# A two-layer graph kernel: a gather ring of 37 slots for 26, with part of x kept in DRAM

### Which function is being tuned?

```python
h = jnp.maximum(_layernorm(x), 0.0)
x = x + _L0_gnn_ref(h, adj, W, a1, a2, W1, b1, ..., W4, b4)
h = jnp.maximum(_layernorm(x), 0.0)
x = x + _L1_gnn_ref(h, adj, pairs, Wq, bq, Wk, bk)

# layer 0: attention over the neighbours (8 heads of 64), then an MLP of four layers
Wh = jnp.einsum('nf,hfd->hnd', x, W)
e = leaky_relu(e_src[:, :, None] + e_dst[:, None, :], 0.2)
att = softmax(jnp.where(adj[None] > 0, e, -9e15), axis=-1)
h = elu(jnp.einsum('hnm,hmd->hnd', att, Wh))
out = relu(relu(relu(enc @ W1.T + b1) @ W2.T + b2) @ W3.T + b3) @ W4.T + b4

# layer 1: scores only for the pairs that are edges ("hits"), 0 for other edges
scores = zeros.at[:, sub, obj].set((q * k).sum(-1) / sqrt(64))
attn = softmax(where(mask, -inf, scores.at[:, di, di].set(1e-07)), axis=2)
return (attn.sum(axis=0) / HEADS) @ inst_feature
```

### What was edited?

The ring has 37 slots. To make room, `x_all` has 20 tiles: x2 of tiles 0 to 11 is stored to a DRAM tensor once it is made, tiles 20 to 31 take its place (t % 20), and in layer 1 it is fetched back. Layer 1 goes through the tiles in the order 12, 13, ..., 31, 0, ..., 11. The loads of x for the first layer norm go through four rows of `x_all`. The waits of the first round of the ring are by buffer of the search, and by `class_ready` beyond the fourth. `ranks(1)` on VectorE stands ahead of `exponents(1)`.

```diff
-RING = 26
+XS = 20
+AWAY = TILES - XS
+SEQ = tuple((j + AWAY) % TILES for j in range(TILES))
+BSEQ = tuple(SEQ[j] // QUAD for j in range(0, TILES, QUAD))
+RING = 37
...
-RING1, AFTER1 = ring_plan([caps(s) for s in range(TILES)])
+RING1, AFTER1 = ring_plan([caps(s) for s in SEQ])
+AFTER0 = [max(after, s - GSEMS) for s, after in enumerate(AFTER0)]
+AFTER1 = [max(after, s - GSEMS) for s, after in enumerate(AFTER1)]
+FIRST_ROUND = [s for s in range(1, TILES) if RING0[s] == 0][0]
...
-        x_all = sb("x_all", [P, TILES, D])
+        x_all = sb("x_all", [P, XS, D])
...
+        def x_row(t):
+            return x_all[:, t % XS, :]
...
@@ sync engine: stores of x2
+            for s in range(AWAY):
+                sp.wait_ge(x2_ready, s + 1)
+                if s >= BUFS:
+                    sp.wait_ge(x2_stored[s % BUFS], 16 * (FRONT_USES + s // BUFS))
+                sp.dma_start(x2_rows[s], x_row(s)).then_inc(x2_stored[s % BUFS], 16)
...
@@ sync engine: loads of the scores, and fetches of x2
-            for b in range(QUADS):
-                if b > 0:
-                    sp.wait_ge(score_used, b)
-                t = b * QUAD % GT
-                sp.dma_start(score_in[:], score_groups[b * QUAD // GT][:, t:t + QUAD, :, :]).then_inc(score_in_sem, 16)
+            def fetch_x2(t):
+                j = SEQ.index(t + XS)
+                sp.wait_ge(out_ready, j + 1)
+                sp.wait_ge(own_made, j + 1)
+                if t >= BUFS:
+                    sp.wait_ge(x2_back[t % BUFS], 16 * (FRONT_USES + t // BUFS))
+                sp.dma_start(x_row(t), x2_rows[t]).then_inc(x2_back[t % BUFS], 16)
...
+            fetched = 0
+            for n in range(QUADS):
+                load_scores(n)
+                while fetched < AWAY and SEQ.index(fetched + XS) < n * QUAD + 1:
+                    fetch_x2(fetched)
+                    fetched += 1
...
@@ gather(s), GpSimd
-                    if AFTER0[s] < 0:
-                        pool.wait_ge(adj_searched, TILES - BUFS + 1 + ((at + k + 1) * ROW - 1) // (SEG * SEGP))
+                    if s < FIRST_ROUND:
+                        buffer = ((at + k + 1) * ROW - 1) // (SEG * SEGP)
+                        if buffer < BUFS:
+                            pool.wait_ge(adj_searched, TILES - BUFS + 1 + buffer)
+                        else:
+                            pool.wait_ge(class_ready, GROUPS)
...
+                if s >= XS:
+                    pool.wait_ge(x2_stored[(s - XS) % BUFS], 16 * (FRONT_USES + (s - XS) // BUFS + 1))
+                    pool.wait_ge(h2_made, s - XS + 1)
                 if s >= GT:
                     gather_x(s, gath_in[s % GSEMS])
...
@@ vector engine, layer 0
                     scale(i)
+                if i == 0:
+                    ranks(1)
                 if i + 1 < TILES:
                     exponents(i + 1)
...
-                if i == 0:
-                    ranks(1)
...
@@ vector engine, output(t)
-                link(v.tensor_tensor(bank[t % 4][:], bank[t % 4][:], x_all[:, t, :], ALU.add))
+                if SEQ[t] < AWAY:
+                    dve.wait_ge(x2_back[SEQ[t] % BUFS], 16 * (FRONT_USES + SEQ[t] // BUFS + 1))
+                link(v.tensor_tensor(bank[t % 4][:], bank[t % 4][:], x_row(SEQ[t]), ALU.add))
```

More of the change, by code:

```diff
@@ L68, in gathered, with gathered_late @@
     return sum(16 * loads(r) for r in range(s % GSEMS, s + 1, GSEMS))
-def gathered_late(s):
-    return (sum(16 * loads(r) for r in range(s % GSEMS, TILES, GSEMS))
-            + sum(16 * caps(r) for r in range(s % GSEMS, s + 1, GSEMS)))
+def gathered_late(j):
+    return (sum(16 * loads(r) for r in range(j % GSEMS, TILES, GSEMS))
+            + sum(16 * caps(SEQ[r]) for r in range(j % GSEMS, j + 1, GSEMS)))
 def widest(b):
@@ L98 @@
 RING0, AFTER0 = ring_plan([caps(s) + 1 for s in range(TILES)])
-RING1, AFTER1 = ring_plan([caps(s) for s in range(TILES)])
-assert all(max(after[:s + 1]) >= s - GSEMS for after in (AFTER0, AFTER1) for s in range(GSEMS, TILES))
+RING1, AFTER1 = ring_plan([caps(s) for s in SEQ])
+AFTER0 = [max(after, s - GSEMS) for s, after in enumerate(AFTER0)]
+AFTER1 = [max(after, s - GSEMS) for s, after in enumerate(AFTER1)]
+FIRST_ROUND = [s for s in range(1, TILES) if RING0[s] == 0][0]
 class Steps:
@@ L134, in gnn_kernel @@
     table1 = nc.dram_tensor("table1", [N, D], F32, kind="Internal").ap()
+    x2_dram = nc.dram_tensor("x2_dram", [N, D], F32, kind="Internal").ap()
     rec_dram = nc.dram_tensor("rec_dram", [N, RECW], F32, kind="Internal").ap()
@@ L224, in gnn_kernel @@
         a_block = sb("a_block", [P, KC * 2 * HEADS])
-        w0T = x_all[:, TILES - KC:TILES, :]
+        w0T = x_all[:, 0:KC, :]
         x_sum = [sb(f"x_sum{b}", [P, 1]) for b in bufs]
@@ L436, in gnn_kernel, with x_front @@
         table1_rows = table1.rearrange("(t p) d -> t p d", p=P)
+        x2_rows = x2_dram.rearrange("(t p) d -> t p d", p=P)
+        x2_stored, x2_back = adj_in, x_in
+        FRONT_USES = TILES // BUFS
+        def x_row(t):
+            return x_all[:, t % XS, :]
+        def x_front(t):
+            return x_all[:, GT + t % BUFS, :]
         rec_groups = rec_dram.rearrange("(g p s) v -> g p s v", g=GROUPS, s=GT)
@@ L630, in plain_sync @@
                 sp.dma_start(table1_rows[t], m_h2).then_inc(m_stored, 16)
-                lone_wait(sp, node_ready, m_stored, 16 * (t + 1))
+                sp.dma_start(x2_rows[t], m_x).then_inc(m_stored, 16)
+                lone_wait(sp, node_ready, m_stored, 32 * (t + 1))
         def plain_vector(dve):
@@ L636, in plain_vector @@
             with dve.Fori(0, TILES) as t:
-                st = Steps(dve, m_dve, 6, t)
+                st = Steps(dve, m_dve, 5, t)
                 dve.wait_ge(m_in, 32 * (t + 1))
@@ L647, in plain_vector @@
                 st.link(v.tensor_tensor(m_x, m_x, m_b4, ALU.add))
-                st(v.tensor_copy(x_all[:, t, :], m_x))
                 at = st(v.bn_stats(m_stats[:], m_x))
@@ L734, in dense1_sync @@
                 sp.dma_start(d_score, agg_rows[t]).then_inc(e_agg_in, 16)
+                sp.dma_start(x_all[:, 0, :], x2_rows[t]).then_inc(e_agg_in, 16)
                 for g in both:
@@ L785, in dense1_tensor @@
             with pe.Fori(0, TILES) as t:
-                pe.wait_ge(e_agg_in, 16 * (t + 1))
+                pe.wait_ge(e_agg_in, 32 * (t + 1))
                 for b in range(TILES):
@@ L852, in dense1_vector @@
                 dve.wait_ge(e_summed, 2 * t + 2)
-                v.tensor_tensor(d_out, bank[0][:], x_all[:, t, :], ALU.add).then_inc(e_out_ready, 1)
+                v.tensor_tensor(d_out, bank[0][:], x_all[:, 0, :], ALU.add).then_inc(e_out_ready, 1)
                 dve.wait_ge(e_out_stored, 16 * (t + 1))
@@ L863, in load_x @@
                     sp.wait_ge(h_made, t - BUFS + 1)
-                if t == TILES - KC:
-                    sp.wait_ge(fold_ready, 1)
-                sp.dma_start(x_all[:, t, :], x_rows[t]).then_inc(x_in[t % BUFS], 16)
+                sp.dma_start(x_front(t), x_rows[t]).then_inc(x_in[t % BUFS], 16)
             def load(t):
@@ L923, in _, with load_scores @@
             sp.wait_ge(hit_stored, 16)
-            for b in range(QUADS):
-                if b > 0:
-                    sp.wait_ge(score_used, b)
-                t = b * QUAD % GT
-                sp.dma_start(score_in[:], score_groups[b * QUAD // GT][:, t:t + QUAD, :, :]).then_inc(score_in_sem, 16)
+            def load_scores(n):
+                if n > 0:
+                    sp.wait_ge(score_used, n)
+                t = BSEQ[n] * QUAD
+                sp.dma_start(score_in[:], score_groups[t // GT][:, t % GT:t % GT + QUAD, :, :]).then_inc(score_in_sem, 16)
+            def fetch_x2(t):
[5 more added lines that the diff above has]
+                sp.dma_start(x_row(t), x2_rows[t]).then_inc(x2_back[t % BUFS], 16)
+            for s in range(AWAY):
+                sp.wait_ge(x2_stored[s % BUFS], 16 * (FRONT_USES + s // BUFS + 1))
+            fetched = 0
[4 more added lines that the diff above has]
+                    fetched += 1
             for n in range(3):
@@ L974, in gather_x @@
             def gather_x(s, landed):
-                g.indirect_dma_start(x_all[:, s, :], None, x,
+                g.indirect_dma_start(x_row(s), None, x,
                                      bass.IndirectOffsetOnAxis(ap=idx_all[:, s, SLOTS:SLOTS + 1], axis=0),
@@ L985, in _ @@
             pool.wait_ge(idx_ready, 1)
-            pool.wait_ge(h_made, GT)
+            pool.wait_ge(fold_ready, 1)
             for s in range(GT):
@@ L1037, in _, with gather_late @@
                                      bounds_check=N - 1, oob_is_err=False).then_inc(hit_in, 16)
[L1039 to L1045, removed]
+            def gather_late(j):
+                t = SEQ[j]
+                if AFTER1[j] >= 0:
+                    pool.wait_ge(agg1_summed, AFTER1[j] + 1)
+                for k in range(caps(t)):
```

(51 more changed lines are left out.)

### Where does the old version spend its time?

The page is one execution under the profiler, slowest core; times in us unless marked ns, Lnnn a source line. Parts: engine busy times, 40 slices in busy tenths (PEclk is TensorE's granted clock), DMA queues, the critical chain, the costliest instruction groups (busy, mean ns, idle before and its releaser), DMA issues. The chain is left out here.

```text
span 967.3 us, 8291 instructions
## 1 busy us (share of the span) xinstructions
PE 619.0 (64%) x2112; PEld 336.9 (35%) x2112; DVE 590.7 (61%) x1575; ACT 284.8 (29%) x590; POOL 581.7 (60%) x571
## 2 busy tenths in 40 slices
PE   3888884777611334899266878794409668286763
PEld 3544442444311332555143445441204223032321
DVE  4589998899958155898437787775133444324331
ACT  4566552556300011335023425344011111101110
POOL 7888830140671477776547777714663777777772
PEclk9998896979855766999597889998659898788887
DMA  9999999899976519775537777614542666556662
GB/s 305 296 350 347 345 365 394 300 332 371 313 210 122 119 38 312 206 210 158 165 94 207 203 206 205 207 44 163 166 116 84 187 202 188 157 158 191 183 184 95
DMA packets 97381, 205.59 MB, mean 213 GB/s; under 512 B 23736, under 2 KB 25525, under 8 KB 97330
## 3 DMA queue, kind: packets, MB, share of 16 engines
q0 software_dynamic: 39008, 110.48, 39.2%
q1 hardware_dynamic: 53714, 85.89, 26.6%
q10 hardware_dynamic: 4608, 8.65, 2.5%
HBM read 183.90 MB, written 28.37 MB: 219 GB/s over the span
## 5 line engine op out<-in xcount | busy, mean ns | idle before, releaser
L1001 POOL DMA_INDIRECT arena<-table,idx_all x188 | 188.2, 1001 | 108.4 <-issue 56.0
L1373 PE MATMUL bank<-arena 128*128 128x512 f32 x312 | 164.0, 685 | 92.2 <-DMA arena<-table,idx_all 65.9
L1043 POOL DMA_INDIRECT arena<-table,idx_all x156 | 157.4, 1009 | 59.7 <-issue 43.3
L1454 DVE FIND_INDEX8 arena<-ones,arena 128x8 uint32<-128x520 f32 x256 | 177.4, 694 | 0.0
L1257 PE MATMUL bank<-arena 128*128 128x512 f32 x256 | 137.2, 685 | 32.1 <-ACT arena L1080 32.1
L1298 PE MATMUL bank<-ident,arena 128*128 128x128 f32 x752 | 94.1, 285 | 66.5 <-DVE arena L1567 66.5
L1373 PEld LDWEIGHTS bank<-arena 128*128 128x128 f32 x312 | 67.0, 222 | 189.1 <-issue 149.0
L1298 PEld LDWEIGHTS bank<-ident,arena 128*128 128x128 f32 x752 | 88.5, 148 | 86.2 <-DVE arena L1567 79.5
L961 POOL DMA_INDIRECT pair_adj<-in_adj_dram,pair_idx x80 | 102.0, 1275 | 25.4 <-issue 24.5
L1748 DVE TENSOR_TENSOR bank<-bank,x_all 128x512 f32<-128x512 f32 x32 | 22.3, 697 | 140.4 <-PE bank L1373 140.3
L1567 DVE TENSOR_TENSOR arena<-arena,bank 128x2048 f32<-128x2048 f32 (+8 forms) x32 | 105.2, 3287 | 1.1
(11 more groups left out here) (212 smaller groups left out, 831.1 us busy)
## 6 DMA issues: line engine op xcount, KB each, us to landing
arena<-in_adj_dram SPq DMA_DIRECT2D x31, 2048.0 KB, 15.7
table<-arena ACTq DMA_DIRECT2D x32, 264.0 KB
x_all<-in_x_dram SPq DMA_DIRECT2D x32, 256.0 KB, 12.4
arena<-table,idx_all POOLq DMA_INDIRECT x344, 3.7
arena<-in_adj_dram SPq DMA_DIRECT2D x2, 1024.0 KB, 6.8
score_dram<-zeros SPq DMA_DIRECT2D x8, 256.0 KB, 5.7
score_in<-score_dram SPq DMA_DIRECT2D x8, 256.0 KB, 3.4
pair_adj<-in_adj_dram,pair_idx POOLq DMA_INDIRECT x80, 6.3
```

The costliest lines, as they stand in the source:

```text
L1001: g.indirect_dma_start(ring[:, at + k, :], None, table0, bass.IndirectOffsetOnAxis(ap=idx_all[:, s, column:column + 1], axis=0), bounds_ch ...
L1043: g.indirect_dma_start(ring[:, RING1[s] + k, 0:D], None, table1, bass.IndirectOffsetOnAxis(ap=idx_all[:, s, k:k + 1], axis=0), bounds_chec ...
L1373: last = mm(bank[t % 4][:], edge_diag[t % 2][:, k, :], ring[:, RING1[t] + k, 0:D], start=(k == 0), stop=(k == caps(t) - 1))
L1454: found_at = v.max_index(found[u][:, g, :], ones8[:], adj_sb[b][:, g, :])
```

### What were the times without the change?

| | before |
|---|---|
| time, median of 3 | 968.5 us (967.58 to 969.62) |
| the profiled execution's own time, its span | 969.07 us, 967.3 us |
| busy: PE, DVE, ACT, POOL | 619.0, 590.7, 284.8, 581.7 us |
| gathers of layer 0 | 188, 1.00 us each |
| gathers of layer 1 | 156, 1.01 us each |
| mean granted TensorE clock | 0.83 |

### Did it help?

Faster: a run takes 5.8% less time than it did.

The changed kernel takes 913.79 us (median of four runs, 913.32 to 915.72) against 969.06 us before, measured beside it: a ratio of 0.9422, 95% interval 0.94 to 0.9443.

The account below looks back on a forecast made before the run. The prediction took GpSimd's stream of indirect gathers, one issued every 1.30 us and stopped by the ring, as the bound; 968.5 - 46 (layer 0) - 9 (layer 1) = 913.5 us, given as 915, range 902 to 932 us.

Parts of the forecast that it names:

- The first stop: Layer 0, first group: 36 us of gathers and record scatters replace 28.5 us of standing still; tile 5 starts near 330.5 us.
- The second group: Layer 0, tiles 17 and 21: 4.8 us gained and nearly all of 18.3 us, before 6 us taken off.
- The deduction: Layer 0: 6 us taken off because VectorE and TensorE have little room to catch up after the wide tile.
- Layer 1, the step that failed: Layer 1: wait for the first output stays, wait for the wide tile goes, 9 us gained.
- The second half: Layer 1: GpSimd's wait for the wide tile, 11.69 us before, goes; 9 us gained.
- The first half: Layer 1: GpSimd's wait for the first output, 6.37 us before, stays, at about 9 us.
- What was to hold it back: Layer 1: scores loaded behind a fetch may hold VectorE a few us, which three tiles of lead absorb.
- TensorE's granted clock: Strongest way to the other side: it falls as TensorE's gaps close, helping bring the end to 975 us; slower 0.04.
- The sum: Whole kernel: 968.5 - 46 (layer 0) - 9 (layer 1) = 913.5 us, given as 915 us.

### Why was the prediction right, and where it was not?

**The main cause.** The change is 5.8% faster because GpSimd, which issues one indirect gather in 1.30 us and sets the pace of layer 0, no longer stands still there waiting for slots of the ring. The kernel before had stops of 28.46, 4.83 and 18.28 us, 51.6 us in sum, and the changed kernel has none; layer 0 is over at 631.77 us, not at 683.42 us, 51.6 us sooner, of which 1.2 us come from an earlier first gather. With the ring alone set back to 26 slots, and x2 through DRAM, the new order and the earlier ranks kept, the stops came back (23.55 + 6.78 + 17.95 us) and the time was 966.44 us. With the first stop alone put back, 22.87 us long, the kernel took 935.96 us, 22 us more: that stop went to the end one for one.

**The first stop.** The step was that 12 gathers and 16 record scatters, 36 us, fill a stop of 28.5 us, and that tile 5's gathers start near 330.5 us. They started at 329.93 us, 29.1 us earlier than before (1.2 us of it from the earlier first gather).

**The second group.** The step was that the stops of 4.8 and 18.3 us among the last 16 tiles of layer 0 go, less 6 us since VectorE and TensorE have little room to catch up after the tile of 16 slots. The deduction was not needed: tile 17, the one of 16 slots, took 27.9 us from its last gather (434.27 us) to its sum (462.1 us), where 26 us was forecast, but the 22 issues up to tile 21's first gather took 30.1 us where 27 was forecast, so 2.2 us were to spare. Behind it the two engines kept up: no gather of layer 0 waited. Layer 0 gained 51.6 us, not 46.

**Layer 1, the step that failed.** The forecast was that the wait for the first output, 6.37 us before, stays at about 9 us while the wait for the wide tile, the one of 15 slots (11.69 us), goes, 9 us gained. The second half is right, and the new order is enough for it: with 26 slots planned for layer 1 alone that stop stayed away too, one of 4.22 us stood in its place, and the kernel took 919.04 us. The first half is mis-sized: the waits for the first outputs came to 13.60 + 1.88 us, and layer 1 gained 2.3 us. Only 17 gathers (13 ahead of the scatter of the hits' scores, 4 behind it), where there were 26 (18 and 8), now lie ahead of the first scatter of the output, so GpSimd is there 9 x 1.30 = 11.7 us sooner. VectorE's last step of the first output began only 4.3 us sooner after layer 1's start (726.23 - 683.42 = 42.8 us before, 670.22 - 631.77 = 38.5 us after): the scores were there 25.9 us after that start, not 31.9 us, and from them to the first matmul it took 5.7 us and not 8.0, but the first tile now has four slots and not one, and its sum took 6.17 us and not 2.11. And 6.37 + 11.7 - 4.3 = 13.8 us is, to 0.2 us, the 13.60 us that the trace has. These are VectorE's rows for the scores and the first output, the kernel before first, then the changed kernel with the 5.50 us that it waits for the sum:

```profile
715.35 0.66 DVE L1709 TENSOR_TENSOR soft<-score_in,slot_bias 128x480 f32<-128x480 f32 x1 [13.96 <-DMA score_in<-score_dram]
...
725.49 0.70 DVE L1748 TENSOR_TENSOR bank<-bank,x_all 128x512 f32<-128x512 f32 x1
726.23 0.69 DVE L1750 TENSOR_TENSOR arena<-bank,arena 128x512 f32<-128x512 f32 x1
```

```profile
657.63 0.33 DVE L1765 TENSOR_TENSOR soft<-score_in,slot_bias 128x160 f32<-128x160 f32 x1 [6.58 <-DMA score_in<-score_dram]
...
662.58 1.41 DVE L1796 TENSOR_TENSOR arena<-ident,bank 128x512 f32<-128x512 f32 x2
669.48 0.70 DVE L1806 TENSOR_TENSOR bank<-bank,x_all 128x512 f32<-128x512 f32 x1 [5.50 <-PE bank L1429]
670.22 0.69 DVE L1808 TENSOR_TENSOR arena<-bank,arena 128x512 f32<-128x512 f32 x1
```

The forecast had not sized that sum. In the windows of the changed kernel (length, busy PE, PEld, DVE, ACT, POOL, granted clock, DMA share, GB/s) it takes 6.17 us at a clock of 0.60:

```profile
663.31:669.48 6.17, 6.17 (x9) 2.76 (x10) 0.68 (x1) 0.90 (x2) 0.00 (x0) 0.60 0.00 0
669.48:682.00 12.52, 12.24 (x28) 4.86 (x26) 12.04 (x22) 2.96 (x4) 6.86 (x7) 1.00 0.39 116
631.00:663.00 32.00, 11.97 (x24) 5.61 (x24) 6.44 (x16) 3.12 (x5) 20.09 (x20) 0.61 0.50 142
```

TensorE was busy 12 of the 32 us ahead of it, at 0.61, and was back at 1.00 right behind it; 0.60 is a mean nearer to the lower of the clock's two levels, 1.2 GHz, and 1.00 is the upper, 2.4 GHz. At the pace of the stretch behind, the nine matmuls recorded would take an estimated 12.24 / 28 x 9 = 3.9 us. The Trainium skill, "TensorE: Matmul & The Clock Gate", Part 1 on the clock gate, says that an idle or cold array is gated to 1.2 GHz and comes back to 2.4 GHz once busy; the trace agrees, with 0.61 through the sparse stretch and 1.00 after it.

That the wait comes from too few issues ahead of it was shown by a run that only moved the first three scatters of the output behind the gathers of the sixth tile: both stops went, layer 1 took 268.3 us in the trace, not 281.6, and the kernel 905.12 us, 8.7 us less. That the new order of tiles gives layer 1 nothing net without the longer ring was shown by the run with 26 slots in both layers: 283.9 us, as before.

**What was to hold it back.** The scores loaded behind a fetch of x2 were to hold VectorE a few us, and three tiles of lead to absorb it. They do hold it, in four places, where the kernel before had no wait; VectorE's timeline of the changed kernel:

```profile
731.34 0.36 DVE L1765 TENSOR_TENSOR soft<-score_in,slot_bias 128x192 f32<-128x192 f32 x1 [3.74 <-DMA score_in<-score_dram]
...
761.19 0.33 DVE L1765 TENSOR_TENSOR soft<-score_in,slot_bias 128x160 f32<-128x160 f32 x1 [4.12 <-DMA score_in<-score_dram]
...
789.32 0.66 DVE L1765 TENSOR_TENSOR soft<-score_in,slot_bias 128x480 f32<-128x480 f32 x1 [3.97 <-DMA score_in<-score_dram]
...
812.73 0.39 DVE L1765 TENSOR_TENSOR soft<-score_in,slot_bias 128x224 f32<-128x224 f32 x1 [1.68 <-DMA score_in<-score_dram]
```

Each of these loads left SyncE's queue right behind a fetch of x2, as its timeline shows for the first of them:

```profile
727.17 0.33 SPq L964 DMA_DIRECT2D x_all<-x_dram  x1
727.55 0.43 SPq L955 DMA_DIRECT2D score_in<-score_dram  x1
```

GpSimd has no stop between 676 and 897 us, so none of it reached the gathers. The stores and fetches of x2 landed 3.6 and 3.8 us after issue in the median. TensorE's granted clock did not fall as its gaps closed; the mean rose from 0.83 to 0.856.

**The sum.** Forecast were 46 + 9 = 55 us, measured by the traces 51.6 + 2.3 = 53.9 us: two mis-sized terms, 5.6 us too little and 6.7 us too much, cancelled, so it was partly luck that the total of 915 us came so near 913.79 us.

### What carries over to other kernels?

Where one in-order engine sets the pace, list what it issues, with the slots that each issue needs and the work that frees them: its stops can be read off that list. The 51.6 us of stops taken out of layer 0 here were gained nearly whole; of the 15.5 us filled in layer 1 by later scatters, 8.7 us showed in the medians. So look behind each stop for what the next wait will be. A longer ring pays where a wide item would otherwise stop everything behind it. When the order of the items is changed as well, count again what lies ahead of each wait: here fewer issues ahead of the first output turned an 11.7 us stop at one place into 9 us more of waiting at another.

### What had not been expected of the hardware

VectorE was expected to have little room to catch up behind the wide tile of layer 0's second group. In fact it had caught up with everything gathered and stood 10.72 us without work until that tile's rows were there, beside a GpSimd without a stop, in the changed kernel:

```profile
439.45 0.35 DVE L1607 TENSOR_TENSOR score_e<-arena 128x128 f32<-128x128 f32 x1 [10.72 <-DMA x_all<-in_x_dram,idx_all]
```

The pace of the gathers did not depend on the DMA traffic around them. GpSimd took 1.00 us for one of layer 0's gathers before and after, although the mean rate over the span rose from 213 to 232 GB/s and 6.3 MB more were moved. The windows of the changed kernel (length, busy POOL, clock, DMA share, GB/s) show the same 16 issues in 20 us at 310 and at 207 GB/s:

```profile
330.00:350.00 20.00, 15.42 (x16) 0.68 0.91 310
...
530.00:550.00 20.00, 15.42 (x16) 1.00 0.72 207
```

The median gather of both layers landed 3.8 us after issue (3.7 before), about three issues later. The Trainium skill, "DMA: Bandwidth & Descriptors", section "Anatomy of one DMA — SWDGE (gpsimd) path", puts most of a DMA's fixed cost into its completion and not into its setup. The trace fits that in part: a gather is issued every 1.30 us while each takes 3.8 us to land; how much of the 3.8 us is completion no run here shows. The fit of that section, 2.0 us and 436 GB/s, makes an estimate of 2.6 us for a gather of 264 KB (128 rows of 2112 bytes); where the two differ, the measured 3.8 us stands.
